# Placing the row maxima of an attention block from ScalarE's queue instead of SyncE's

## The diff under test

ScalarE issues the two transfers of a placement right after the negation that they read, in its own list. It waits for that negation's completion as SyncE did. SyncE's list loses the 32 MD steps and is otherwise in the same order; all other lists are as before.

```diff
@@ ORDER["sp"] (the other lines lose their MD steps in the same way)
-        RD3.0 WS0.1 MD0.0 WS1.1 WS2.1 MD1.0 XL0.3 WS3.1 RD0.1 MD2.0 RD1.1 WS0.2 MD3.0 WS1.2 RD2.1 RD3.1 MD0.1 WS2.2 WS3.2 MD1.1
+        RD3.0 WS0.1 WS1.1 WS2.1 XL0.3 WS3.1 RD0.1 RD1.1 WS0.2 WS1.2 RD2.1 RD3.1 WS2.2 WS3.2 RD0.2 XL0.4 RD1.2 ST0.0 WS0.3 RL0.1
@@ ORDER["act"] (each MTi.b is now followed by MDi.b)
-        XT1.1 V0.0 QK0.1 QK1.1 G0.0 HI0.1 HL0.0 HI1.1 QK2.1 V1.0 G1.0 QK3.1 HL1.0 G2.0 MT0.0 G3.0 HL2.0 B0.0 B1.0 HI2.1 HL3.0 G4.0
+        XT1.1 V0.0 QK0.1 QK1.1 G0.0 HI0.1 HL0.0 HI1.1 QK2.1 V1.0 G1.0 QK3.1 HL1.0 G2.0 MT0.0 MD0.0 G3.0 HL2.0 B0.0 B1.0 HI2.1 HL3.0
@@ block.sync
-                elif kind == "MD":
-                    need(sp, max_ready, GROUPS * b + i + 1)
-                    for a in range(2):
-                        sp.dma_start(q_st[64 * a + STACK:64 * a + STACK + 1, 2 * i:2 * i + 2, :].bitcast(F32),
-                                     minus_max[8 * a:8 * a + 8, i % 2, :].bitcast(F32))\
-                            .then_inc(max_placed[i % 2], 16)
@@ block.scalar
+                elif kind == "MD":
+                    need(act, max_ready, GROUPS * b + i + 1)
+                    for a in range(2):
+                        act.dma_start(q_st[64 * a + STACK:64 * a + STACK + 1, 2 * i:2 * i + 2, :].bitcast(F32),
+                                     minus_max[8 * a:8 * a + 8, i % 2, :].bitcast(F32))\
+                            .then_inc(max_placed[i % 2], 16)
```

More of the change, by code:

```diff
@@ L70 @@
         XL0.0 ID0.0 WL0.0 WL1.0 BI0.0 FL0.0 FL1.0 CL0.0 CL1.0 FL2.0 XL0.1 WS0.0 WS1.0 WS2.0 WS3.0 RL0.0 XL0.2 RD0.0 RD1.0 RD2.0
-        RD3.0 WS0.1 MD0.0 WS1.1 WS2.1 MD1.0 XL0.3 WS3.1 RD0.1 MD2.0 RD1.1 WS0.2 MD3.0 WS1.2 RD2.1 RD3.1 MD0.1 WS2.2 WS3.2 MD1.1
[L72 to L76, removed]
+        RD3.0 WS0.1 WS1.1 WS2.1 XL0.3 WS3.1 RD0.1 RD1.1 WS0.2 WS1.2 RD2.1 RD3.1 WS2.2 WS3.2 RD0.2 XL0.4 RD1.2 ST0.0 WS0.3 RL0.1
+        RD2.2 WS1.3 RD3.2 WS2.3 WS3.3 RD0.3 XL0.5 ST0.1 RL0.2 RD1.3 WS0.4 RD2.3 WS1.4 RD3.3 WS2.4 WS3.4 ST0.2 RD0.4 XL0.6 RL0.3
+        RD1.4 WS0.5 RD2.4 RD3.4 WS1.5 WS2.5 WS3.5 XL0.7 RD0.5 ST0.3 RL0.4 RD1.5 WS0.6 RD2.5 WS1.6 RD3.5 WS2.6 WS3.6 RD0.6 ST0.4
+        RL0.5 RD1.6 WS0.7 WS1.7 RD2.6 WS2.7 RD3.6 WS3.7 RD0.7 ST0.5 RD1.7 RL0.6 RD2.7 RD3.7 ST0.6 RL0.7 ST0.7
     """,
@@ L128 @@
         WQ0.0 WQ1.0 XT0.0 WO0.0 XT1.0 WV0.0 WH0.0 WC0.0 WH1.0 SQ0.0 WC1.0 SQ1.0 WH2.0 HI0.0 WC2.0 HI1.0 HI2.0 SQ2.0 HI3.0 XT0.1
-        XT1.1 V0.0 QK0.1 QK1.1 G0.0 HI0.1 HL0.0 HI1.1 QK2.1 V1.0 G1.0 QK3.1 HL1.0 G2.0 MT0.0 G3.0 HL2.0 B0.0 B1.0 HI2.1 HL3.0 G4.0
-        V0.1 G5.0 B2.0 B3.0 B4.0 B5.0 B6.0 B7.0 HL4.0 MT1.0 B8.0 B9.0 XT0.2 HL5.0 XT1.2 HI3.1 B10.0 B11.0 PV0.0 B12.0 B13.0 QK0.2
-        QK1.2 MT2.0 B14.0 B15.0 B16.0 B17.0 HI0.2 B18.0 B19.0 DN0.0 HI1.2 DN1.0 QK2.2 B20.0 B21.0 QK3.2 MT3.0 G0.1 B22.0 B23.0 PV1.0
@@ L132 @@
[L132 to L147, removed]
@@ L148 @@
-        B3.5 G5.5 B4.5 B5.5 B6.5 B7.5 HL4.5 B8.5 B9.5 HL5.5 B10.5 B11.5 B12.5 B13.5 PV0.5 XT0.7 XT1.7 DN0.5 B14.5 B15.5 B16.5 B17.5
-        QK0.7 QK1.7 MT2.5 B18.5 B19.5 HI0.7 DN1.5 G0.6 HI1.7 QK2.7 QK3.7 B20.5 B21.5 B22.5 B23.5 PV1.5 B24.5 B25.5 MT3.5 B26.5 B27.5
-        HI2.7 B28.5 B29.5 HL0.6 B30.5 B31.5 B32.5 B33.5 PV2.5 B34.5 B35.5 B36.5 B37.5 MT0.6 V1.6 B38.5 B39.5 PV3.5 HI3.7 B0.6 B1.6
-        G1.6 V0.7 B2.6 B3.6 AT0.5 AT1.5 MT1.6 G2.6 HL1.6 G3.6 HL2.6 B4.6 G4.6 B5.6 B6.6 B7.6 HL3.6 G5.6 HL4.6 B8.6 B9.6 HL5.6 B10.6
@@ L152 @@
[L152 to L155, removed]
@@ L156 @@
-        B25.7 B26.7 B27.7 B28.7 B29.7 B30.7 B31.7 B32.7 B33.7 B34.7 B35.7 B36.7 B37.7 PV2.7 B38.7 B39.7 AT0.7 PV3.7 AT1.7 DN1.7
+        XT1.1 V0.0 QK0.1 QK1.1 G0.0 HI0.1 HL0.0 HI1.1 QK2.1 V1.0 G1.0 QK3.1 HL1.0 G2.0 MT0.0 MD0.0 G3.0 HL2.0 B0.0 B1.0 HI2.1 HL3.0
+        G4.0 V0.1 G5.0 B2.0 B3.0 B4.0 B5.0 B6.0 B7.0 HL4.0 MT1.0 MD1.0 B8.0 B9.0 XT0.2 HL5.0 XT1.2 HI3.1 B10.0 B11.0 PV0.0 B12.0
+        B13.0 QK0.2 QK1.2 MT2.0 MD2.0 B14.0 B15.0 B16.0 B17.0 HI0.2 B18.0 B19.0 DN0.0 HI1.2 DN1.0 QK2.2 B20.0 B21.0 QK3.2 MT3.0
@@ new lines @@
+        MD3.0 G0.1 B22.0 B23.0 PV1.0 B24.0 B25.0 B26.0 B27.0 B28.0 B29.0 HL0.1 B30.0 B31.0 B32.0 B33.0 PV2.0 B34.0 B35.0 B36.0 B37.0
+        AT0.0 V1.1 B38.0 B39.0 HI2.2 PV3.0 MT0.1 MD0.1 G1.1 G2.1 HI3.2 HL1.1 G3.1 HL2.1 AT1.0 MT1.1 MD1.1 HL3.1 G4.1 V0.2 B0.1 B1.1
+        B2.1 B3.1 B4.1 B5.1 B6.1 B7.1 G5.1 HL4.1 B8.1 B9.1 HL5.1 XT0.3 XT1.3 B10.1 B11.1 B12.1 B13.1 PV0.1 QK0.3 QK1.3 DN0.1 HI0.3
+        B14.1 B15.1 MT2.1 MD2.1 B16.1 B17.1 G0.2 B18.1 B19.1 HI1.3 QK2.3 DN1.1 B20.1 B21.1 B22.1 B23.1 PV1.1 B24.1 B25.1 MT3.1 MD3.1
@@ new lines @@
+        B26.1 B27.1 HL0.2 QK3.3 B28.1 B29.1 B30.1 B31.1 B32.1 B33.1 PV2.1 B34.1 B35.1 B36.1 B37.1 B38.1 B39.1 V1.2 HI2.3 PV3.1 AT0.1
+        G1.2 G2.2 HI3.3 AT1.1 MT0.2 MD0.2 HL1.2 G3.2 HL2.2 V0.3 G4.2 B0.2 B1.2 MT1.2 MD1.2 B2.2 B3.2 HL3.2 B4.2 B5.2 B6.2 B7.2 G5.2
+        HL4.2 B8.2 B9.2 XT0.4 XT1.4 HL5.2 B10.2 B11.2 PV0.2 B12.2 B13.2 QK0.4 DN0.2 B14.2 MT2.2 MD2.2 B15.2 QK1.4 B16.2 B17.2 B18.2
+        B19.2 HI0.4 DN1.2 G0.3 HI1.4 HL0.3 QK2.4 B20.2 B21.2 B22.2 PV1.2 B23.2 B24.2 B25.2 MT3.2 MD3.2 B26.2 B27.2 QK3.4 B28.2 B29.2
@@ new lines @@
+        B30.2 B31.2 B32.2 B33.2 PV2.2 B34.2 B35.2 AT0.2 B36.2 B37.2 V1.3 B38.2 B39.2 HI2.4 PV3.2 G1.3 G2.3 HI3.4 HL1.3 G3.3 HL2.3
+        AT1.2 MT0.3 MD0.3 MT1.3 MD1.3 HL3.3 G4.3 G5.3 V0.4 HL4.3 B0.3 HL5.3 B1.3 B2.3 B3.3 B4.3 B5.3 B6.3 B7.3 XT0.5 DN0.3 XT1.5
+        B8.3 B9.3 B10.3 B11.3 PV0.3 B12.3 B13.3 B14.3 B15.3 QK0.5 QK1.5 MT2.3 MD2.3 B16.3 B17.3 B18.3 B19.3 HI0.5 DN1.3 HI1.5 QK2.5
+        QK3.5 G0.4 B20.3 B21.3 B22.3 B23.3 PV1.3 B24.3 B25.3 MT3.3 MD3.3 B26.3 B27.3 B28.3 HL0.4 B29.3 B30.3 B31.3 B32.3 B33.3 PV2.3
@@ new lines @@
+        B34.3 B35.3 B36.3 B37.3 MT0.4 MD0.4 V1.4 B38.3 B39.3 PV3.3 HI2.5 B0.4 AT0.3 B1.4 G1.4 G2.4 HL1.4 HL2.4 G3.4 HI3.5 AT1.3 G4.4
+        V0.5 B2.4 B3.4 MT1.4 MD1.4 HL3.4 HL4.4 G5.4 B4.4 B5.4 B6.4 B7.4 XT0.6 XT1.6 HL5.4 B8.4 B9.4 PV0.4 B10.4 B11.4 QK0.6 B12.4
+        B13.4 MT2.4 MD2.4 B14.4 B15.4 QK1.6 B16.4 B17.4 B18.4 B19.4 HI0.6 DN0.4 HI1.6 DN1.4 B20.4 B21.4 B22.4 B23.4 PV1.4 B24.4
+        B25.4 MT3.4 MD3.4 B26.4 B27.4 G0.5 QK2.6 B28.4 HL0.5 B29.4 B30.4 B31.4 B32.4 B33.4 PV2.4 B34.4 B35.4 B36.4 B37.4 MT0.5 MD0.5
@@ new lines @@
+        AT0.4 QK3.6 V1.5 B38.4 B39.4 HI2.6 PV3.4 B0.5 B1.5 G1.5 G2.5 HI3.6 HL1.5 G3.5 HL2.5 AT1.4 MT1.5 MD1.5 G4.5 HL3.5 V0.6 B2.5
+        B3.5 G5.5 B4.5 B5.5 B6.5 B7.5 HL4.5 B8.5 B9.5 HL5.5 B10.5 B11.5 B12.5 B13.5 PV0.5 XT0.7 XT1.7 DN0.5 B14.5 B15.5 B16.5 B17.5
+        QK0.7 QK1.7 MT2.5 MD2.5 B18.5 B19.5 HI0.7 DN1.5 G0.6 HI1.7 QK2.7 QK3.7 B20.5 B21.5 B22.5 B23.5 PV1.5 B24.5 B25.5 MT3.5 MD3.5
+        B26.5 B27.5 HI2.7 B28.5 B29.5 HL0.6 B30.5 B31.5 B32.5 B33.5 PV2.5 B34.5 B35.5 B36.5 B37.5 MT0.6 MD0.6 V1.6 B38.5 B39.5 PV3.5
@@ new lines @@
+        HI3.7 B0.6 B1.6 G1.6 V0.7 B2.6 B3.6 AT0.5 AT1.5 MT1.6 MD1.6 G2.6 HL1.6 G3.6 HL2.6 B4.6 G4.6 B5.6 B6.6 B7.6 HL3.6 G5.6 HL4.6
+        B8.6 B9.6 HL5.6 B10.6 B11.6 PV0.6 B12.6 B13.6 DN0.6 MT2.6 MD2.6 B14.6 B15.6 B16.6 B17.6 B18.6 B19.6 DN1.6 B20.6 B21.6 B22.6
+        B23.6 PV1.6 B24.6 B25.6 B26.6 MT3.6 MD3.6 B27.6 G0.7 B28.6 B29.6 HL0.7 B30.6 B31.6 B32.6 B33.6 PV2.6 B34.6 B35.6 B36.6 B37.6
+        V1.7 MT0.7 MD0.7 B38.6 B39.6 PV3.6 B0.7 B1.7 G1.7 G2.7 AT0.6 AT1.6 MT1.7 MD1.7 HL1.7 G3.7 HL2.7 B2.7 B3.7 G4.7 HL3.7 G5.7
@@ L157 @@
+        HL4.7 B4.7 B5.7 B6.7 B7.7 B8.7 B9.7 HL5.7 B10.7 B11.7 PV0.7 DN0.7 B12.7 MT2.7 MD2.7 B13.7 B14.7 B15.7 B16.7 B17.7 B18.7
+        B19.7 B20.7 B21.7 B22.7 B23.7 PV1.7 MT3.7 MD3.7 B24.7 B25.7 B26.7 B27.7 B28.7 B29.7 B30.7 B31.7 B32.7 B33.7 B34.7 B35.7
+        B36.7 B37.7 PV2.7 B38.7 B39.7 AT0.7 PV3.7 AT1.7 DN1.7
     """,
```

## What the kernel has to compute

```python
def reference(x, wq, bq, wk, bk, wv, bv, wo, bo, w_gate, w_up, w_down):
    xn = _layernorm(x, axis=-1)
    q, k, v = xn @ wq + bq, xn @ wk + bk, xn @ wv + bv      # 16 heads of 16, q and k rotated
    scores = einsum('bhqd,bhkd->bhqk', q, k) / sqrt(16) + causal
    s = softmax(scores) @ v @ wo + bo
    g = silu(ffn(xn, w_gate, w_up, w_down))                 # weights are int32 / 127
    return x + s * g
```

## Where the time went without the edit

| | |
|---|---|
| time, median of 3 runs | 496.82 us (496.71 to 497.31) |
| profiled execution: its own time, and its span | 497.34 us, 495.5 us |
| mean granted TensorE clock | 0.977 |
| TensorE busy | 460.3 us, 93% |
| VectorE busy | 404.0 us, 82% |
| GpSimd busy | 342.4 us, 69% |
| ScalarE busy | 330.6 us, 67%, 621 instructions |
| SyncE waiting for ScalarE's `minus_max` at the placement | 93.4 us in 29 waits |
| SyncE waiting for ScalarE's `probs` ahead of the reads of parts | 35.6 us in 18 waits |
| chain that ended last, by engine | TensorE 86%, DMA 4%, VectorE 4%, ScalarE 3%, issue 2% |

### Its profile

The page is one execution under the profiler, slowest core; times in us unless marked ns, Lnnn a source line. Parts: engine busy times, 40 slices in busy tenths (PEclk is TensorE's granted clock), DMA queues, the critical chain, the costliest instruction groups (busy, mean ns, idle before and its releaser), DMA issues.

```text
span 495.5 us, 10583 instructions
## 1 busy us (share of the span) xinstructions
PE 460.3 (93%) x3393; PEld 321.1 (65%) x3393; DVE 404.0 (82%) x1368; ACT 330.6 (67%) x621; POOL 342.4 (69%) x428
## 2 busy tenths in 40 slices
PE   1628999999999999999999999999999999999995
PEld 1426766667675776667776786767675776577544
DVE  4665899789886989789879999779886998999923
ACT  3933386686748675685668768686758766767691
POOL 4686987995599855996479966997479734324340
PEclk9957899999999999999999999999999999999998
DMA  7369536454426615456093735656244803550201
GB/s 283 146 235 275 149 130 173 138 154 159 108 61 206 204 67 149 143 156 193 2 232 108 187 116 151 170 130 192 65 122 162 233 20 87 155 104 1 87 2 45
DMA packets 38855, 68.15 MB, mean 138 GB/s; under 512 B 4240, under 2 KB 8976, under 8 KB 38800
## 3 DMA queue, kind: packets, MB, share of 16 engines
q1 hardware_dynamic: 38800, 67.46, 46.9%
HBM read 37.82 MB, written 29.36 MB: 136 GB/s over the span
## 4 chain that ended last, share of the span: by engine, by line
PE 86%; DMA 4%; DVE 4%; ACT 3%; issue 2%; SPq 1%; POOL 0%; ACTq 0%; DVEq 0%; POOLq 0%
PE ps_w L522 44%; PE ps_w L532 20%; PE ps_w L605 15%; PE ps_w L614 3%; PE ps_w L620 2%; ACT probs L738 2%; PE ps_w L543 1%; DMA q_st<-minus_max 1%; DMA k_st<-parts_k 1%; DMA parts_k<-at_lo 1%; PE ps_w L584 1%; DMA xn<-x 1%; DVE stats L797 1%; DVE rope_t L399 1%; SPq L501 0%
## 5 line engine op out<-in xcount | busy, mean ns | idle before, releaser
L826 DVE CUSTOM_DVE_ANT_0 ps_w<-ps_w,cst 128x384 f32<-128x384 f32 (+3 forms) x512 | 235.4, 522 | 27.3 <-PE ps_w L532 25.9
L738 ACT ACTIVATE probs<-ps_w 128x512 f32<-128x512 f32 x320 | 170.0, 609 | 17.1 <-PE ps_w L532 13.7
L907 POOL TENSOR_SCALAR_AFFINE_SELECT probs<-probs 128x256 f32<-128x256 f32 (+1 forms) x224 | 94.4, 447 | 62.3 <-ACT probs L738 62.2
L605 PE MATMUL ps_w<-probs,vals 128*32 128x512 f32 (+3 forms) x1024 | 80.8, 438 | 0.0
L522 PE MATMUL ps_w<-xt_hi,wgu_hi 128*128 128x512 f32 x192 | 79.2, 412 | 0.0
L522 PE MATMUL ps_w<-xt_lo,wgu_hi 128*128 128x512 f32 x192 | 75.7, 394 | 0.0
L826 DVE DVE_READ_ACCUMULATOR2_ANT row_max<- 128x1 f32 x512 | 72.0, 141 | 0.0
L532 PE MATMUL ps_w<-q_st,k_st 49*128 49x384 f32 (+3 forms) x512 | 68.1, 346 | 2.0 <-DMA q_st<-minus_max 1.4
L532 PE MATMUL ps_w<-k_st,q_st 48*128 48x384 f32 (+3 forms) x512 | 64.1, 340 | 2.6 <-DMA k_st<-parts_k 2.3
L532 PEld LDWEIGHTS ps_w<-q_st,k_st 49*128 49x128 f32 x512 | 40.8, 185 | 31.1 <-issue 16.7
L532 PEld LDWEIGHTS ps_w<-k_st,q_st 48*128 48x128 f32 x512 | 41.5, 187 | 26.5 <-issue 16.7
(11 more groups left out here) (95 smaller groups left out, 810.1 us busy)
## 6 DMA issues: line engine op xcount, KB each, us to landing
q_st<-parts_q SPq DMA_DIRECT2D x64, 192.0 KB, 3.6
k_st<-parts_k SPq DMA_DIRECT2D x64, 192.0 KB, 4.4
parts_q<-high_low SPq DMA_DIRECT2D x16, 512.0 KB, 3.2
parts_k<-high_low SPq DMA_DIRECT2D x14, 512.0 KB, 3.2
xn<-x SPq DMA_DIRECT2D x8, 512.0 KB, 4.7
parts_q<-high_low SPq DMA_DIRECT2D x16, 256.0 KB, 3.6
res<-x_t SPq DMA_DIRECT2D x8, 512.0 KB, 4.6
result<-res SPq DMA_DIRECT2D x8, 512.0 KB, 3.1
```

What stands on the lines that cost most here:

```text
L605: last = pe.matmul(ps_o[32 * hh:32 * hh + 32, kt * P:SEQ], vals[:, b % 2, kt, head * VW:head * VW + 32], probs[:, 2 * c + hh % 2, col:col ...
L738: nc.scalar.activation(probs[:, 2 * c + a, :], w_of(kind, b, i // 2, a)[:, :], ACT.Exp, scale=QSCALE).then_inc(exp_done, 1)
L826: last = nc.vector.tensor_tensor_reduce(out=ps[:, col:col + w], in0=ps[:, col:col + w], in1=cst[:, C_MASK + SEQ - w:C_MASK + SEQ], scale=1 ...
L907: nc.gpsimd.affine_select(out=v, in_=v, compare_op=ALU.is_ge, fill=0.0, base=0, pattern=[[0, n], [1, P]], channel_multiplier=-1).then_inc( ...
```

## On the chip

The edit cost 5.9% of the run time.

The changed kernel takes 525.67 us (524.0 to 526.49, 4 runs) against 496.76 us (495.21 to 497.31, 4 runs) of the kernel before: slower by 28.9 us, ratio 1.0593 with a 95% interval of 1.0566 to 1.0619. The profiled execution took 525.5 us, with a span of 523.7 us and a mean granted TensorE clock of 0.975.

The account below looks back on a forecast made before the run. The prediction took TensorE to bound the kernel, busy 60.00 of 60 us. It summed 496.8 - 1 (gain) + 12 (ScalarE's holds reaching TensorE) = 508 us, with 498.5 to 520 in 8 of 10 cases.

Parts of the forecast that it names:

- The price of an issue: In ScalarE's queue behind each negation: two issues of 0.64 us plus 0.2 us of waiting, 1.5 us of hold per group.
- The rival of a cheap issue: An issue holds ScalarE only about 0.1 us, bank slack hides every hold, 495.5 us; chance of faster 0.10.
- The quarter: Share of ScalarE's 1.5 us holds estimated to reach TensorE through late PSUM evictions: 0.4 us x 32 = 12 us.
- mean bank turnover of 3.9 us: TensorE's eight PSUM banks: each reused about every 3.9 us, mostly filling, queueing and eviction; 1.5 us should exceed some groups' slack.
- The small gain: At SyncE and the placements: earlier placed maxima and a queue freed for loads, credited with 1 us.

## Review

### Why the prediction named the right mechanism and missed the size

**The main cause.** Issuing two transfers holds ScalarE for about 1.4 us, 32 times, in front of evictions that TensorE's next banks depend on. TensorE starts late by 0.9 us a group on average (28.9 us / 32), and never makes it up, as it was busy for 60.00 of 60 us before (between 220 and 280 us) and is the engine that bounds the kernel. Shown by taking the transfers away and keeping the time: with a 1.5 us copy on ScalarE in their place the kernel took 521.09 us against 496.79; with two transfers that nothing reads, SyncE placing the maxima as before, it took 527.45. With the wait alone and no issue it took 496.96.

**The price of an issue was right.** The prediction assumed 0.64 us per issue and 0.2 us for the wait, 1.5 us a group; the trace shows 627 ns and 1.58 us added in the group shown. The page "Perfetto Trace Analysis" of the Trainium skill, section "DMA Instruction — HWDGE (DVE, Sync)", says that the profiled window of such an instruction ends when its sequencer is free for the next one, and that the data movement isn't in it. This trace agrees: the next exponential starts 0.1 us after the second window closes. So the duration of an issue on SyncE could be read as time taken from ScalarE.

**The rival of a cheap issue was wrong.** The prediction's alternative was an issue of only 0.1 us, and 495.5 us for the kernel. ScalarE's queue charges what SyncE's did.

**The step that failed: "I estimate that a quarter reaches TensorE: 0.4 us x 32 = 12 us."** It was 0.9 us of 1.5, some 60%, and the sum came to 508 instead of 525.67 us. The quarter rested on ScalarE's idle share (42 of 60 us busy) and on a mean bank turnover of 3.9 us. Neither is a slack. What ScalarE can absorb is its next gap behind the hold, and what TensorE is spared depends on the evictions in front of that gap. In the group at 212 us the gap was 0.65 us, with five evictions before it. Three kernels add 0.91 us there (one of the two transfers issued by ScalarE, the other by SyncE), 1.36 us (the copy) and 1.58 us (the change); each time half a microsecond was absorbed and the rest went through: 0.39, 0.89 and 1.06 us. Over the whole kernel the picture is alike. From a negation's start to the start of ScalarE's next instruction behind the hold, the mean of the 32 grew by 0.09 us with the wait alone, 0.63 us with one transfer from each queue, 1.05 us with the copy and 1.23 us with the change. The kernels lost 0.2, 10.9, 24.3 and 28.9 us, which per group is 0.01, 0.34, 0.76 and 0.90 us: the three longer holds came through less about 0.3 us each, and the shortest cost nothing measurable.

ScalarE's idle third mostly lay where it does not help. TensorE fell no further behind after six of the 32 negations; behind five of these ScalarE had been idle for 1.1 to 2.0 us right before its first or second step. Behind two others it had idled for 1.4 and 1.1 us only after two evictions, and there TensorE still lost 1.2 us each time.

**The small gain was not there.** The prediction credited 1 us for earlier placements and a freed SyncE. TensorE's wait for placed maxima stayed (1.4 us before, 1.9 after), and its one wait for loaded parts was 3.9 us instead of 2.3. That SyncE's issue already followed the negation at once was read rightly (0.02 us behind the end of the one at 211.78 us).

**A smaller part is the clock.** The table of busy time by stretch in the changed kernel (window in us, its length, then busy us of TensorE, its weight loads, VectorE, ScalarE and GpSimd with their instructions, granted clock, DMA share, GB/s):

```profile
240.80:248.60 7.80, 6.36 (x33) 4.51 (x32) 5.21 (x12) 2.90 (x7) 0.23 (x1) 1.00 0.11 40
248.60:252.10 3.50, 3.50 (x18) 2.59 (x16) 2.60 (x7) 3.23 (x8) 2.63 (x4) 0.51 0.00 0
...
494.40:497.80 3.40, 3.40 (x28) 1.66 (x28) 1.64 (x8) 2.63 (x6) 1.59 (x5) 0.50 0.00 0
```

Two holds come one behind the other at 240.8 us. TensorE is then busy for 6.36 of 7.80 us, and for the next 3.5 us the granted clock is 0.51, the 1.2 GHz level, where matmuls of 512 columns take 0.63 us each and 0.39 us at the full clock. The kernel before ran at 1.00 from 100 to 470 us. Half speed for 3.5 us costs at most 1.7 of the 28.9 us in this execution, and the second such stretch, at 494.4 us, behind 4.4 us in which TensorE was busy for 2.66, at most another 1.7. Against this stands the start, where the kernel before had the lower clock (0.74 on average from 40 to 52 us, 0.86 in the changed one); the mean granted clock moved only from 0.977 to 0.975. The kernel with the copy had a clock of 0.50 for 6.8 us behind the same two holds, so at most 3.4 of its 24.3 us are the clock's.

**What stays open.** Whether SyncE's list without its waits gains or loses a little: the nearest pair of kernels, the change and the one with unread transfers, are 1.8 us apart with overlapping intervals, and differ in 64 transfers besides. Open as well is why TensorE did fall back by 1.0 us behind the first negation (60.5 us), although ScalarE had a gap of 1.5 us before its second step there.

### What to carry to other kernels

Before moving an issue onto an engine that evicts PSUM, take its duration from the queue that has it now, and look in the timeline at the steps right behind the new place. Here a gap of over 1 us right before the evicting engine's first or second step hid the hold in five places of six, and one behind two evictions did not. On average all but about 0.3 us of the time added reached the saturated TensorE, although ScalarE was idle for a third of the span. An engine that has nothing else to do is the cheapest place to wait and to issue, even when its wait looks large: SyncE waited for 93.4 us in front of these placements, and TensorE for 1.4 us. If an issue must sit on the evicting engine, the place for it is in front of a long gap, and two such places should not come together; no such placing was run here.

### What the runs showed of the hardware

A transfer of about 4 KB with one destination row takes 0.63 us of ScalarE's time to issue, far more than the 0.16 us between the starts of a 128x128 negation and the operation behind it. The page "DMA: Bandwidth & Descriptors" of the Trainium skill, section "Issuing engines are not separate DMA queues", says that issuing from several engines saves only the time that the sequencer takes to initiate a DMA, usually small beside the DMA itself. The first half agrees with the runs, as TensorE's wait for the placements did not shrink (1.4 us before, 1.9 us after). That the time is small beside the DMA does not make it small beside the work of the engine that pays it: 64 issues of 627 ns are 40 us of ScalarE, and cost 28.9 us of the kernel.

A page that counts busy time hides such a move: ScalarE's busy time fell by 1.1 us while it became what TensorE waits for. The gap's releaser named TensorE as well. The row that tells is that of the issuing queue in the timeline, between the two operations of the engine.
